# A graph network on one core: the cell writes of the adjacency move into the dense stage, beside its first pass, and the nodes are laid out anew

## The chip, the cores and the metric

One core of one Trainium2 chip runs one program. The metric is the time of one execution on the device, in microseconds (us).

## What is computed

12500 nodes with 48 features, 200000 edges sorted by their destination `dst`, and four graph layers, each added to its input and normalised over the features:

```python
x = layernorm(x + L0(x, edge_weight1, src, dst))         # softmax over each node's edges, weighted sum, elu
x = layernorm(x + L1(x, edge_index, edge_attr_40, ...))  # gated messages, summed at src
x = layernorm(x + L2(x, ...))                            # two GraphConv: segment_sum(x[src], dst) @ w_rel + x @ w_root + b
x = layernorm(x + L3(x, ...))                            # ChebConv with K = 4: three propagations
```

L2 and L3 need five sums over the same graph. They are the five passes of the dense stage below.

## The kernel before, in words

The nodes are padded to 12544 = 128 partitions x 98 blocks (`NB`). Node n lies in partition n // 98, block n % 98, in SBUF and in the tables alike. The edges come in 1568 chunks (`CHUNKS`) of 128.

- `setup` (L184) loads the inputs through the one queue of SyncE (SP), X first, over 127 partitions and then the last one, then the small weights, then the edge lists. VectorE waits for all node inputs (L256 is the load helper), then for the edges, and works out per edge its place in the chunk, its place in the adjacency (`cell_at`) and the like, in passes over 128 x 1664 tiles (L406 on). POOL gathers the embeddings.
- `gather_pass` (L638) is layer 0: POOL gathers the source rows of each chunk (L685), 1568 indirect DMAs.
- `rank_nodes`, `rank_rows`, `nodes0` and `rank_table` finish layer 0. `final_cells` (L1118) fixes the number of each cell. From here `put_cells` (L1132) may write cells: for each chunk one indirect DMA of POOL writes 128 bytes to 128 places of the adjacency `adj` (L1138). `CELL_PARTS` says how many chunks go out beside which stage: 88 in `nodes0`, 24 in `rank_table`, 1306 in `rest_of_cells` (L1145, a block in which nothing else is done), 84 in `nodes1`, 66 in `project`.
- `edge_pass` is layer 1, `nodes1` its end. It doesn't need the adjacency.
- `project` (L1162) multiplies X by the first GraphConv's weights, 7 blocks in a round: turned by TensorE, copied by ScalarE, multiplied, and taken by six VectorE operations of 336 columns each into `xps[0]` (three bf16 parts of each number) and `T`.
- `dense_stage` (L1247): the adjacency is 14 groups (`AG`) of 1024 columns, in bytes. A pass (`q`, 0 to 4) goes over the groups, a group over 14 tiles (`NT`) of 7 blocks (`TB`). A tile is loaded by SP (L1335, 896 KB, four buffers), cast to bf16 by VectorE (4 blocks, L1663) and ScalarE (3 blocks, L1372), and multiplied by TensorE in 56 matmuls (L1422). At the end of a group VectorE takes the sums from PSUM (`take`, L1471). Groups 0 and 1 hold partial sums of runs, one column per chunk: they are turned, summed by a scan (L1482), turned back, scattered to `btab` by 13 indirect DMAs of POOL (L1734) and read again piece by piece (L1709). The nodes of group g are worked on while group g + 1 runs (`lagged`). In pass 0 that is `conv1`: sums plus `T`, relu, turn, multiply by `wc2`, three bf16 parts into `xps[1]`, and the new `T`. The last group's nodes are done beside the first group of the next pass. A column belongs to a block n % 98, so each group needs cells of all chunks.
- At the end SP stores blocks 0 to 79 over 127 partitions (L1344), a rest (L1345), and the last 18 blocks when VectorE is done (L1347).

The order inside each engine is written out by hand, with semaphores between engines. Where a wait is for the cells of `put_cells`, POOL makes it at the end of that block.

Of the kernel before, what the change touches and what calls it, by code (L numbers as in the profile page):

```python
# [72 lines left out]
def gnn(nc, a, out):  # L73
    ROLES.clear()
    ctx = ExitStack()
    with ctx:
# [36 lines left out]
        cell_n = sb("cell_n", [P, CHUNKS], U8)  # L113
        cells_put = [ctx.enter_context(nc.semaphore(f"cells_put{i}")) for i in range(UG)]
# [48 lines left out]
        rest_of_cells(nc, L)  # L163
# [16 lines left out]
LAST_P = N // NB  # L180
LAST_B = N - LAST_P * NB


def setup(nc, a, L):  # L184
# [4 lines left out]
    with ExitStack() as c:  # L189
# [26 lines left out]
        z_i = sb("z_i", [P, NB], I32)  # L216
        EP = sb("EP", [P, NB, 2 * GE])
# [24 lines left out]
        s_z = sem("s_z")  # L242
        s_at = sem("s_at")
# [7 lines left out]
        def _(sp):  # L251
            n = [0]

            def ld(dst, src):
                n[0] += 16
                sp.dma_start(dst, src).then_inc(s_ld if "all" in done else s_nodes, 16)  # L256

            sp.wait_ge(s_ms, 1)
            for tile, name in ((X, "x"), (mult, "node_vec"), (z_i, "node_type_119")):
                v = a[name]  # L260
                if name == "x":
                    ld(tile[0:LAST_P, :, :], v[0:LAST_P * NB, :].rearrange("(p b) d -> p b d", b=NB))
                    ld(tile[LAST_P:LAST_P + 1, 0:LAST_B, :], v[LAST_P * NB:N, :].rearrange("(p b) d -> p b d", p=1))
                else:
                    ld(tile[0:LAST_P, :], v[0:LAST_P * NB].rearrange("(p b) -> p b", b=NB))
                    ld(tile[LAST_P:LAST_P + 1, 0:LAST_B], v[LAST_P * NB:N].rearrange("(p b) -> p b", p=1))
# [14 lines left out]
            done["all"], n[0] = n[0], 0  # L281
            with nc.allow_non_contiguous_dma(reason="one element per chunk"):
                for tile, name in ((s_i, "src"), (d_i, "dst"), (LG, "edge_weight1"), (DIST, "edge_weight")):
                    v = a[name].rearrange("e o -> (e o)") if name == "edge_weight1" else a[name]
                    ld(tile[:, 0:FT, :], v[0:FT * P * P].rearrange("(k q p) -> q k p", q=P, p=P))
                    ld(tile[0:FR, FT, :], v[FT * P * P:FULL * P].rearrange("(q p) -> q p", p=P))
                    ld(tile[FR:FR + 1, FT, 0:REST], v[FULL * P:E].rearrange("(q p) -> q p", q=1))

                before = a["dst"][0:FULL * P].rearrange("(c p) -> c p", p=P)[:, P - 1:P]
                after = a["dst"][0:FULL * P].rearrange("(c p) -> c p", p=P)[:, 0:1]  # L290
                ld(pl_i[1:P, 0:1], before[0:P - 1, :])
                ld(pl_i[:, 1:FT], before[P - 1:P * FT - 1, :].rearrange("(k q) o -> q (k o)", q=P))
                ld(pl_i[0:FR + 1, FT:FT + 1], before[P * FT - 1:P * FT + FR, :])
                ld(nf_i[:, 0:FT], after[1:P * FT + 1, :].rearrange("(k q) o -> q (k o)", q=P))
                ld(nf_i[0:FR - 1, FT:FT + 1], after[P * FT + 1:P * FT + FR, :])
                ld(nf_i[FR - 1:FR, FT:FT + 1], a["dst"][FULL * P:FULL * P + 1].rearrange("(q p) -> q p", q=1))
            done["edges"] = n[0]
# [17 lines left out]
            sp.wait_ge(s_nodes, done["all"])  # L315
# [11 lines left out]
        def _(pool):  # L327
# [13 lines left out]
            pool.wait_ge(s_nodes, done["all"])  # L341
# [9 lines left out]
        def _(dve):  # L351
# [35 lines left out]

            small(emb[:], embT[:], GE, TYPES)
# [4 lines left out]
            V3.memset(col[5][:], 0.0).then_inc(s_tt, 1)  # L393
            small(w1[:], g("w1T")[:], 2 * R, 2 * D)
# [41 lines left out]
            to_cols(S, g("src_i")[:])  # L436
# [4 lines left out]
            to_cols(Q, g("loc_ns")[:, 0:CHUNKS])  # L441

# [7 lines left out]
            v(V3.tensor_scalar(Q[:], Dd[:], 1.0 / NB, 0.5 / NB - 0.5, ALU.mult, ALU.add))  # L450
            v(V3.tensor_scalar(Q[:], Q[:], ROUND, None, ALU.add))
            v(V3.tensor_scalar(Q[:], Q[:], -ROUND, None, ALU.add))
            v(V3.scalar_tensor_tensor(out=PR[:], in0=Q[:], scalar=-float(NB), in1=Dd[:], op0=ALU.mult, op1=ALU.add))
            v(V3.tensor_scalar(wrap, PR[:], NB - 2 * CB + BC - 0.5, -float(NB), ALU.is_ge, ALU.mult))
            v(V3.tensor_tensor(PR[:], PR[:], wrap, ALU.add))
            v(V3.scalar_tensor_tensor(out=PR[:], in0=PR[:], scalar=float(P), in1=Q[:], op0=ALU.mult, op1=ALU.add))
# [19 lines left out]
            v(V3.scalar_tensor_tensor(out=Q[:].rearrange("p k q -> p (k q)"), in0=Dd[:].rearrange("p k q -> p (k q)"),  # L476
# [55 lines left out]
            to_row(run[0], rows[0])  # L532
            v(V3.memset(rows[3], -1.0))
# [12 lines left out]
            v(V3.tensor_tensor(run[0][:], run[0][:], run[1][:], ALU.subtract))  # L546
# [50 lines left out]
        def _(act):  # L597
# [289 lines left out]
def rank_rows(nc, L, name, mat, K, W, table):  # L887

    arena, node_idx = L["arena"], L["node_idx"]
    with ExitStack() as c:  # L890
# [58 lines left out]
        def _(pool):  # L949
# [1132 lines left out]
```

## Time and profile before

| | us |
|---|---|
| median of 3 runs (lowest, highest) | 11532.26 (11527.49, 11548.81) |
| the profiled execution's own time | 11529.5 |
| its span in the trace | 11527.9 |
| busy in it: TensorE, VectorE, ScalarE, POOL | 7876.8, 5589.0, 3357.7, 6133.4 |

Times in the rows are in us from the start of the span, unless marked ns. PE is TensorE, PEld its weight loads, DVE VectorE, ACT ScalarE, POOL GpSimd, SP SyncE, and SPq and the like an engine's queue. In a timeline row stand start, duration, engine, line, operation, output <- input, and in brackets how long the engine had been idle and what ended it. PEclk is the granted clock of TensorE as a share of full speed, and the DMA share is that of sixteen engines.

### The profile page before, as it was taken

Reading aid. Unit: us, or ns where it says so; the run is one execution under the profiler, and the core shown is the slowest. Engines: PE = TensorE matmul, PEld = TensorE weight load, DVE = VectorE, ACT = ScalarE, POOL = GpSimd, SP = SyncE. Lnnn points to the kernel's source line nnn. Section 1 sums busy time; section 2 is a strip of 40 time slices with the busy share of each in tenths; the row PEclk is TensorE's granted clock in tenths of the full one; section 3 lists DMA queues with packets and bytes.
Section 4 is the critical chain, followed back from the end, with each engine's and each line's share of the span. In section 5 each row is a group of like instructions: output and inputs, shape, how many; then the busy total and the mean of one; then the engine's idle time right before and its main releaser. Section 6 shows DMA issues by size and latency. Waiting matters only on the chain. (4 is left out here: it accounts for less than half of the span.)

```text
span 11527.9 us, 233818 instructions
## 1 busy us (share of the span) xinstructions
PE 7876.8 (68%) x80213; PEld 7270.4 (63%) x80213; DVE 5589.0 (48%) x10853; ACT 3357.7 (29%) x3448; POOL 6133.4 (53%) x5184
## 2 busy tenths in 40 slices
PE   1566666640000000999999999928999999999997
PEld 1455555540000000888888888818999999999997
DVE  4555555521000000444444444446777777777775
ACT  0000000000000000111111111106776767777775
POOL 4577777757777776888888888871001010010100
PEclk8677777755555555666666666659999999999998
DMA  3545454425100000555555555516777778878785
GB/s 92 96 136 137 137 137 136 135 54 29 8 0 0 0 0 6 59 56 56 56 57 56 56 56 56 53 37 223 253 253 238 235 237 270 275 259 268 260 271 194
DMA packets 1476881, 1423.17 MB, mean 123 GB/s; under 512 B 1253705, under 2 KB 1263201, under 8 KB 1475456
## 3 DMA queue, kind: packets, MB, share of 16 engines
q1 hardware_dynamic: 1131760, 1276.22, 38.7%
q0 software_dynamic: 344592, 138.92, 12.3%
q8 instruction: 452, 7.41, 0.3%
q14 instruction: 77, 0.63, 0.0%
HBM read 1129.10 MB, written 285.46 MB: 123 GB/s over the span
## 5 line engine op out<-in xcount | busy, mean ns | idle before, releaser
L1422 PE MATMUL ds_sums<-xp,ds_cnt 128*128 128x144 bf16 x54880 | 3465.7, 227 | 111.7 <-DVE ds_cnt L1663 46.5
L1422 PEld LDWEIGHTS ds_sums<-xp,ds_cnt 128*128 128x128 bf16 x54880 | 3447.6, 98 | 126.4 <-issue 106.7
L1372 ACT CAST ds_cnt<-ds_raw 128x3072 bf16<-128x3072 uint8 x980 | 2697.1, 2752 | 944.8 <-PE ds_sums L1422 890.4
L1858 POOL DMA_INDIRECT scat<-e_sums,e_sidx x1568 | 2434.3, 1552 | 509.5 <-issue 365.5
L1663 DVE CAST ds_cnt<-ds_raw 128x4096 bf16<-128x4096 uint8 x980 | 2250.9, 2297 | 868.2 <-PE ds_sums L1422 746.7
L1138 POOL DMA_INDIRECT adj<-cell_n,cell_at x1568 | 1605.3, 1024 | 532.4 <-issue 476.6
L1912 PE MATMUL e_p_l<-id_b,e_part 128*128 128x128 bf16 x1568 | 460.2, 299 | 2031.1 <-ACT e_part L1872 2031.1
L685 POOL DMA_INDIRECT p_rows<-tab_in,src_i x1568 | 1504.8, 960 | 568.4 <-issue 476.7
L1912 PEld LDWEIGHTS e_p_l<-id_b,e_part 128*128 128x128 bf16 x1568 | 244.8, 156 | 2032.0 <-issue 2031.2
L1984 DVE MEMSET e_attr<- 128x640 f32 x1 | 0.6, 592 | 1940.5 <-PEq L1147 1940.5
L1709 POOL DMA_DIRECT2D ds_more<-btab x60 | 69.3, 1154 | 1459.9 <-DVE ds_ring L1530 801.7
L2011 DVE TENSOR_SCALAR e_later<-e_sums,first_max,spare_id 128x4 f32<-128x4 f32 x392 | 116.8, 298 | 1450.4 <-DMA scat<-e_sums,e_sidx 1450.4
L1941 PEld LDWEIGHTS e_p_r<-e_wrow,e_hotT 128*128 128x128 f32 x3136 | 628.6, 288 | 150.3 <-issue 116.5
L779 DVE TENSOR_TENSOR arena<-arena,p_win 50x128 f32 x1568 | 439.0, 280 | 524.7 <-issue 353.8
L804 PE MATMUL p_spread<-ident,p_key 128*128 128x128 f32 x3136 | 670.9, 380 | 5.0 <-ACT p_key L717 5.0
L1941 PE MATMUL e_p_r<-e_wrow,e_hotT 128*128 128x81 f32 x3136 | 644.6, 374 | 25.3 <-DVE e_hotT L1997 17.7
L1896 ACT COPY e_sums<-e_p_m 128x208 f32<-128x208 f32 x392 | 130.2, 332 | 1818.2 <-DMA scat<-e_sums,e_sidx 1251.4
L804 PEld LDWEIGHTS p_spread<-ident,p_key 128*128 128x128 f32 x3136 | 576.8, 275 | 116.8 <-issue 116.8
L1872 ACT COPY e_part<-parts 128x12 bf16 (+1 forms) x392 | 73.3, 187 | 1951.4 <-PEq L1147 1951.4
L815 PE MATMUL p_win<-p_hot,p_msg 128*50 128x128 f32 x3136 | 589.6, 351 | 51.9 <-DVE p_msg L754 16.9
L727 ACT COPY tmp_room<-p_found 128x8 f32 (+1 forms) x392 | 64.8, 165 | 1841.1 <-PE p_found L793 1841.1
L1951 PEld LDWEIGHTS e_p_m<-e_msg,e_eq 128*128 128x128 f32 x3136 | 572.4, 272 | 17.0 <-issue 7.7
(357 smaller groups left out, 9616.1 us busy)
## 6 DMA issues: line engine op xcount, KB each, us to landing
ds_raw<-adj SPq DMA_DIRECT2D x980, 896.0 KB, 4.6
adj<-OUT SPq DMA_DIRECT2D x392, 448.0 KB
e_wrow<-tab_rank SPq DMA_DIRECT2D x1568, 40.5 KB
e_attr<-in_edge_attr_dram SPq DMA_DIRECT2D x195, 160.0 KB
p_rows<-tab_in,src_i POOLq DMA_INDIRECT x1568
emb_edge<-p_rows SPq DMA_DIRECT2D x392, 64.0 KB
adj<-cell_n,cell_at POOLq DMA_INDIRECT x1568, 2.1
e_es<-emb_edge SPq DMA_DIRECT2D x196, 128.0 KB
```

The costliest lines, as they stand in the source:

```text
L685: nc.gpsimd.indirect_dma_start(out=rows[:, s, j, :], out_offset=None, in_=table[:, :], in_offset=bass.IndirectOffsetOnAxis(ap=src_i[:, g * ...
L779: nc.vector.tensor_tensor(into, into, win[0:M, s % 2, j, :], ALU.add).then_inc(s_acc, 1)
L804: ins = nc.tensor.matmul(spread[b][:, j, :], key[:, b, j:j + 1].to_broadcast([P, P]), L["ident"][:], start=True, stop=True)
L815: ins = nc.tensor.matmul(win[0:M, b, j, :], msg[:, b, j, :], hot[:, b, j, :], start=True, stop=True)
L1138: nc.gpsimd.indirect_dma_start(out=cells[:, :], out_offset=bass.IndirectOffsetOnAxis(ap=L["cell_at"][:, c:c + 1], axis=0), in_=L["cell_n"] ...
L1372: nc.scalar.copy(cnt[:, n % 2, TD:TB, :], raw[:, n % ABUF, TD:TB, :]).then_inc(s_ca, 1)
L1422: ins = nc.tensor.matmul(sums[:, j, (k - 3 * j) * XW:(k - 3 * j + 1) * XW], cnt[:, n % 2, b, k * P:(k + 1) * P], xp[:, t * TB + b, :], sta ...
L1663: V.tensor_copy(cnt[:, n % 2, 0:TD, :], raw[:, n % ABUF, 0:TD, :]).then_inc(s_cd, 1)
L1858: nc.gpsimd.indirect_dma_start(out=L["scat"][j][:, :], out_offset=bass.IndirectOffsetOnAxis(ap=sidx[:, s, j:j + 1], axis=0), in_=sums[:, s ...
L1912: nc.tensor.matmul(p_l[:, j, :], part[:, b, j, 0:1].to_broadcast([P, P]), L["id_b"][:], start=True, stop=True)
L1941: ins = nc.tensor.matmul(p_r[b][:, j, :], hotT[:, j, :], wrow[:, sl, j, :], start=True, stop=True)
L1951: ins = nc.tensor.matmul(p_m[:, j, :], eq[:, (s - 1) % 2, j, :], msg[:, j, :], start=True, stop=True)
```

## The change

Node n now lies in partition n % 128, block n // 128, in SBUF. The DRAM tables keep their form (row = partition x 98 + block), so source and destination numbers are converted in `setup` (`S`, `RD`). Since the edges are sorted by destination, the cells of one group of columns come from neighbouring chunks.

- `rest_of_cells` is gone. `CELL_PARTS` is (88, 24, 0, 84, 60). The other 1312 chunks are written by POOL at the start of the dense stage, in 82 granules of 16, each announced by `s_prog` once it has landed, one granule behind the issue.
- The first pass takes its groups in the order 2 to 13, 0, 1. SP waits before each group for the number of granules that it needs (`need`, counted in `final_cells`).
- In the first eleven groups (`ACT_ONLY`) ScalarE casts all seven blocks of a tile. In the last three VectorE takes four again.
- The nodes of the first pass are no longer worked on beside it. VectorE only adds the sums to `T`. After the pass come the sums of the runs, and then conv1 slab by slab (7 blocks), each ahead of its tile in the first group of the second pass.
- `setup` loads the edges first, then the weights. X is loaded through ScalarE's queue over 128 partitions, `node_vec` and `node_type` over 97 rows and then turned by TensorE.
- The stores at the end go over 128 partitions.

```diff
+CELL_PARTS = (88, 24, 0, 84, 60)
+AHEAD = sum(CELL_PARTS)
+GRAN = 16
+GRANS = (CHUNKS - AHEAD) // GRAN
+PASS0 = tuple(range(2, AG)) + (0, 1)
+ACT_ONLY = AG - 3
+E0_PARTS, E0_READ, E0_STEPS = 4, 6, 7
@@ gnn
-        rest_of_cells(nc, L)
@@ setup, SP
             sp.wait_ge(s_ms, 1)
-            for tile, name in ((X, "x"), (mult, "node_vec"), (z_i, "node_type_119")):
...
+            load_edges(ld)
...
+            for tile, name in ((mult_r, "node_vec"), (z_r, "node_type_119")):
+                ld(tile[0:WHOLE, :], a[name][0:WHOLE * P].rearrange("(b p) -> b p", p=P))
+                ld(tile[WHOLE:NB, 0:PART], a[name][WHOLE * P:N].rearrange("(b p) -> b p", b=1))
@@ setup, VectorE
+            v(V3.tensor_scalar(Q[:], S[:], 1.0 / P, 0.5 / P - 0.5, ALU.mult, ALU.add))
+            v(V3.tensor_scalar(Q[:], Q[:], ROUND, None, ALU.add))
+            v(V3.tensor_scalar(Q[:], Q[:], -ROUND, None, ALU.add))
+            v(V3.tensor_scalar(S[:], S[:], float(NB), None, ALU.mult))
+            v(V3.scalar_tensor_tensor(out=S[:], in0=Q[:], scalar=1.0 - float(NB * P), in1=S[:], op0=ALU.mult, op1=ALU.add))
...
+            v(V3.scalar_tensor_tensor(out=RD[:], in0=PR[:], scalar=float(NB), in1=Q[:], op0=ALU.mult, op1=ALU.add))
@@ setup, ScalarE
+            act.dma_start(X[:, 0:WHOLE, :], a["x"][0:WHOLE * P, :].rearrange("(b p) d -> p b d", p=P)).then_inc(s_x, 16)
+            act.dma_start(X[0:PART, WHOLE, :], a["x"][WHOLE * P:N, :]).then_inc(s_x, 16)
@@ final_cells
+    for g in range(AG - 2):
+        bound = float(min((g + 1) * CB, NB - 2 * CB + BC) * P)
+        v(V.tensor_scalar(ahead[:, g, :], L["step_dst"][:], bound, None, ALU.is_lt))
+    v(V.tensor_reduce(reach, ahead, AX.X, ALU.add))
+    v(V.tensor_scalar(L["need"][:], reach, 1.0, None, ALU.max))
@@ dense_stage, SP
+            for i, g in enumerate(PASS0):
+                if 2 <= g < AG:
+                    granules = sp.value_load(L["need"][0:1, g - 2:g - 1], min_val=1, max_val=GRANS)
+                    sp.wait_ge(s_prog, granules)
+                else:
+                    sp.wait_ge(s_prog, -(-(min((g + 1) * AW, CHUNKS) - AHEAD) // GRAN))
+                for t in range(NT):
...
+                    sp.dma_start(raw[:, n % ABUF, :, :], cells[:, g, t * TB:(t + 1) * TB, :]).then_inc(s_in[n % ABUF], 16)
...
-            sp.dma_start(real[:, 0:early, :], T[0:LAST_P, 0:early, :]).then_inc(s_out, 16)
+            sp.dma_start(real[:, 0:early, :], T[:, 0:early, :]).then_inc(s_out, 16)
             sp.wait_ge(s_v, steps_before(PASSES, 2))
-            sp.dma_start(real[:, early:NB, :], T[0:LAST_P, early:NB, :]).then_inc(s_out, 16)
+            sp.dma_start(real[:, early:WHOLE, :], T[:, early:WHOLE, :]).then_inc(s_out, 16)
+            sp.dma_start(out[WHOLE * P:N, :], T[0:PART, WHOLE, :]).then_inc(s_out, 16)
@@ dense_stage, ScalarE
+                    at = 0 if i < ACT_ONLY else TD
+                    nc.scalar.copy(cnt[:, n % 2, at:TB, :], raw[:, n % ABUF, at:TB, :]).then_inc(s_ca, 1)
@@ dense_stage, TensorE, in each tile of the second pass's first group
+                        if t + 1 < NT:
+                            multiply0(t + 1)
+                        if t + 2 < NT:
+                            turn0(t + 2)
+                        pe.wait_ge(s_e0, t * E0_STEPS + E0_PARTS)
@@ dense_stage, VectorE
+            def take0(i):
...
+                take(0, i, 0, ring[:, g % 2, 0:CB, :])
...
+                V.tensor_tensor(T[:, k, :], T[:, k, :], ring[:, g % 2, 0:k.stop - k.start, :], ALU.add).then_inc(s_acc0, 1)
+            def add0(i):
...
+                V.tensor_tensor(ring[:, i % 2, 0:TB, :], more0[:, i % 2, :, :], T[:, i * TB:(i + 1) * TB, :],
+                                ALU.add).then_inc(s_add0, 1)
+            def finish0(i):
...
+                v(V.tensor_copy(xp[:, k, 0:D], y))
+                v(V.tensor_tensor(r, y, xp[:, k, 0:D], ALU.subtract))
+                v(V.tensor_copy(xp[:, k, D:2 * D], r))
+                v(V.tensor_tensor(xp[:, k, 2 * D:3 * D], r, xp[:, k, D:2 * D], ALU.subtract))
+                v(V.tensor_tensor(r, y, loops[:, k].rearrange("p (b o) -> p b o", o=1).to_broadcast([P, TB, D]), ALU.mult))
+                v(V.tensor_tensor(r, r, z, ALU.add))
+                v(V.tensor_tensor(T[:, k, :], r, X[:, k, :], ALU.add))
...
+            for i, g in enumerate(PASS0):
...
+                    if i >= ACT_ONLY:
+                        cast_waits(dve, 0, i, 0, t)
+                        V.tensor_copy(cnt[:, n % 2, 0:TD, :], raw[:, n % ABUF, 0:TD, :]).then_inc(s_cd, 1)
+                    if t == 0 and i:
+                        take0(i - 1)
...
+            take0(AG - 1)
...
+            run_sums(0, 3)
+            run_sums(0, 6)
@@ dense_stage, POOL
+            def granule_done(i):
+                for h in range(2):
+                    pool.wait_ge(s_cell[2 * (i % 2) + h], 16 * (GRAN // 2) * (i // 2 + 1))
+                pool.sem_inc(s_prog, 1)
+            for i in range(GRANS):
+                for k in range(GRAN):
+                    c = AHEAD + i * GRAN + k
+                    nc.gpsimd.indirect_dma_start(
+                        out=late[:, :], out_offset=bass.IndirectOffsetOnAxis(ap=L["cell_at"][:, c:c + 1], axis=0),
+                        in_=L["cell_n"][:, c:c + 1], in_offset=None).then_inc(s_cell[2 * (i % 2) + k % 2], 16)
+                if i:
+                    granule_done(i - 1)
+            granule_done(GRANS - 1)
```

## Rows read from the trace of the kernel before

**Rows 1.** stretches: us, then PE, PEld, DVE, ACT, POOL busy, PEclk, DMA share, GB/s

```profile
24.00:114.00 90.00, 0.00 (x0) 0.00 (x0) 0.00 (x0) 0.00 (x0) 0.00 (x0) 1.00 0.06 27
394.00:2388.00 1994.00, 1327.12 (x7840) 1104.41 (x7840) 1134.59 (x3136) 127.20 (x784) 1504.76 (x1568) 0.73 0.50 135
2913.00:4575.00 1662.00, 0.00 (x0) 0.00 (x0) 0.00 (x0) 0.00 (x0) 1264.30 (x1306) 0.50 0.02 0
7829.00:8557.00 728.00, 722.34 (x11241) 718.79 (x11242) 535.44 (x376) 548.60 (x208) 44.65 (x25) 1.00 0.77 254
...
11460.00:11528.00 68.00, 0.00 (x0) 0.00 (x0) 0.00 (x0) 0.00 (x0) 0.00 (x0) 0.50 0.06 26
```

**Rows 2.** timeline, POOL and ScalarE around the block of cell writes

```profile
2912.96 0.97 POOL L1138 DMA_INDIRECT adj<-cell_n,cell_at  x1 [20.12 <-PEq L1147]
...
4574.27 0.97 POOL L1138 DMA_INDIRECT adj<-cell_n,cell_at  x1 [0.30 <-issue]
4584.77 0.30 ACT L1872 COPY e_part<-parts 128x12 bf16<-128x12 bf16 x2 [1951.38 <-PEq L1147]
```

**Rows 3.** page, costliest groups: busy us, mean ns, idle before them

```profile
L1422 PE MATMUL ds_sums<-xp,ds_cnt 128*128 128x144 bf16 x54880 | 3465.7, 227 | 111.7 <-DVE ds_cnt L1663 46.5
...
L1372 ACT CAST ds_cnt<-ds_raw 128x3072 bf16<-128x3072 uint8 x980 | 2697.1, 2752 | 944.8 <-PE ds_sums L1422 890.4
...
L1663 DVE CAST ds_cnt<-ds_raw 128x4096 bf16<-128x4096 uint8 x980 | 2250.9, 2297 | 868.2 <-PE ds_sums L1422 746.7
```

**Rows 4.** timeline, VectorE and POOL in nodes1

```profile
7604.85 5.06 DVE L1108 TENSOR_TENSOR OUT<-OUT,bet 128x4704 f32<-128x4704 f32 x1
7605.96 4.79 POOL L1138 DMA_INDIRECT adj<-cell_n,cell_at  x1 [0.30 <-issue]
```

**Rows 5.** timeline, the dense stage's first load and first matmul

```profile
7822.02 26.02 SPq L1335 DMA_DIRECT2D ds_raw<-adj  x10
...
7829.41 20.79 PE L1422 MATMUL ds_sums<-xp,ds_cnt 128*128 128x144 bf16 x310 [41.37 <-ACT ds_cnt L1372]
```

**Rows 6.** timeline, sums of the runs and their scatter in the first pass

```profile
7935.70 1.58 PE L1434 MATMUL ds_aux<-ident,ds_first 128*48 128x128 f32 x13
...
7938.17 3.60 DVE L1482 TENSOR_TENSOR_SCAN ds_xT<-ds_same,ds_aux 48x1664 f32<-48x1664 bf16 x1
...
7951.77 1.00 POOL L1734 DMA_INDIRECT btab<-ds_send,run_idx  x1 [128.67 <-DVE ds_send L1489]
...
7963.41 2.64 POOL L1734 DMA_INDIRECT btab<-ds_send,run_idx  x1 [0.31 <-issue]
...
7980.36 0.96 POOL L1734 DMA_INDIRECT btab<-ds_send,run_idx  x1 [0.30 <-issue]
7980.42 2.75 ACT L1372 CAST ds_cnt<-ds_raw 128x3072 bf16<-128x3072 uint8 x1 [0.75 <-PE ds_sums L1422]
...
7988.87 0.56 DVE L1530 TENSOR_TENSOR ds_ring<-ds_ring,ds_more 128x384 f32<-128x384 f32 x1 [5.46 <-DMA ds_more<-btab]
```

**Rows 7.** timeline, VectorE in project, one round to the next

```profile
7714.08 0.51 DVE L1156 CAST xp<-j_prod 128x336 bf16<-128x336 f32 x1 [3.52 <-PE j_prod L1223]
...
7720.81 0.51 DVE L1156 CAST xp<-j_prod 128x336 bf16<-128x336 f32 x1 [3.52 <-PE j_prod L1223]
```

**Rows 8.** timeline, VectorE taking the second pass's first group

```profile
8610.39 1.69 DVE L1471 TENSOR_REDUCE ds_first<-ds_sums 128x144 f32<-128x432 f32 x3
```

**Rows 9.** timeline, VectorE starting on the edges

```profile
142.24 1.03 DVE L406 CAST S<-s_i 128x1664 f32<-128x1664 int32 x1 [9.36 <-DMA nf_i<-in_dst_dram]
```

**Rows 10.** DMA issues, 140:340 and 2560:2745, KB each, us to landing

```profile
tab_in<-X SPq DMA_DIRECT2D x1, 2352.0 KB, 22.5
...
tab_dst<-tmp_room SPq DMA_DIRECT2D x1, 2352.0 KB, 49.1
```

**Rows 11.** timeline, the last VectorE operation

```profile
11457.21 0.66 DVE L1547 TENSOR_TENSOR T<-ds_ring,ds_root 128x480 f32<-128x480 f32 x1
```

**Rows 12.** one line of the code, L1138, the cell writes

```profile
DMA to landing us min/median/max: 2.1/2.1/39.9
```

More of the change, by code:

```diff
@@ L280, in _ @@
             ld(g("wc3")[:].rearrange("i (k o) -> i k o", k=4), a["L3_gnn_weight"].rearrange("k i o -> i k o"))
[L281 to L297, printed above, removed]
+            done["all"] = n[0]
             sp.wait_ge(s_tt, 1)
@@ L1300, in walk @@
         def walk(engine, group):
-            for q in range(PASSES):
+            for q in range(1, PASSES):
                 for g in range(4):
@@ new lines, in turn0, with multiply0 @@
+            def turn0(i):
+                pe.wait_ge(s_add0, i + 1)
+                if i:
+                    pe.wait_ge(s_xT0, i)
+                nc.tensor.nop(nofuse=True)
+                for r in range(TB):
+                    ins = nc.tensor.transpose(flat[0:D, r * P:(r + 1) * P], ring[:, i % 2, r, :], ident[:])
+                ins.then_inc(s_turn0, 1)
+            def multiply0(i):
+                pe.wait_ge(s_xT0, i + 1)
+                if i:
+                    pe.wait_ge(s_e0, (i - 1) * E0_STEPS + E0_READ)
+                nc.tensor.nop(nofuse=True)
+                for r in range(TB):
+                    ins = nc.tensor.matmul(mult0[:, r, 0:2 * D], xT[:, r * P:(r + 1) * P], L["wc2"][:], start=True, stop=True)
+                ins.then_inc(s_prod0, 1)
@@ new lines, in tile @@
+            def tile(n, t, xp, take_at):
+                for j in range(3):
+                    if t == 0 and take_at is not None:
+                        pe.wait_ge(s_take, take_at + j)
+                    for b in range(TB):
+                        for k in range(3 * j, min(3 * j + 3, CB)):
+                            ins = nc.tensor.matmul(
+                                sums[:, j, (k - 3 * j) * XW:(k - 3 * j + 1) * XW],
+                                cnt[:, n % 2, b, k * P:(k + 1) * P], xp[:, t * TB + b, :],
+                                start=(t == 0 and b == 0 and k == 3 * j), stop=(t == NT - 1 and b == TB - 1),
+                                skip_group_check=True)
+                    if t == NT - 1 and j < 2:
+                        ins.then_inc(s_bank, 1)
+                ins.then_inc(s_used, 1)
@@ L1445, in group @@
                     k, e, w = lag
-                    if k == 0 and t == 3:
-                        turn(k, e, it, w, 3)
-                    if k == 0 and t == 6:
-                        multiply(k, e, it, w)
                     if k == 1 and t == 7:
@@ L1453, in group @@
                         multiply(k, e, it, w)
-            for q in range(PASSES):
+            for i, g in enumerate(PASS0):
+                for t in range(NT):
+                    n = i * NT + t
+                    if i >= ACT_ONLY:
+                        pe.wait_ge(s_cd, n + 1)
+                    pe.wait_ge(s_ca, n + 1)
+                    nc.tensor.nop(nofuse=True)
+                    tile(n, t, xps[0], 3 * i - 2 if i else None)
+            turn_runs(0)
+            turn_back(0)
+            turn0(0)
+            multiply0(0)
+            turn0(1)
+            for q in range(1, PASSES):
                 for g in range(AG):
@@ L1460, in _, with take @@
             V = nc.vector
-            def take(q, g, it):
-                into = first[:, g * CB:(g + 1) * CB, :] if g < 2 else ring[:, g % 2, 0:CB, :]
+            def take(q, g, it, into=None):
+                if into is None:
+                    into = first[:, g * CB:(g + 1) * CB, :] if g < 2 else ring[:, g % 2, 0:CB, :]
                 for j in range(3):
@@ new lines, in _ @@
+            dve.sem_inc(s_cd, ACT_ONLY * NT)
+            for i, g in enumerate(PASS0):
+                for t in range(NT):
+                    n = i * NT + t
+                    if i >= ACT_ONLY:
+                        cast_waits(dve, 0, i, 0, t)
+                        V.tensor_copy(cnt[:, n % 2, 0:TD, :], raw[:, n % ABUF, 0:TD, :]).then_inc(s_cd, 1)
+                    if t == 0 and i:
+                        take0(i - 1)
+                    if i < 2:
+                        k = slice(t * TB, (t + 1) * TB)
+                        to, bias = (T, L["l2b1"]) if i == 0 else (X, L["l2b2"])
+                        V.tensor_tensor(to[:, k, :], to[:, k, :], bias[:].rearrange("p (o d) -> p o d", o=1)
+                                        .to_broadcast([P, TB, D]), ALU.add).then_inc(s_pre, 1)
@@ L1705, in piece @@
                 k = slice(lo, lo + w) if isinstance(lo, int) else bass.ds(lo, w)
-                if not (q == 0 and e == 2):
+                if not (q == 1 and e == 2):
                     pool.wait_ge(s_v, at + (1 - STEPS_OF[q] if e > 2 else 0))
```

286 lines of the change are left out of this document (165 added, 121 removed).

## The prediction

> **What bounds the kernel now.** I read the stages first. Between 2913 and 4575 us only POOL works: TensorE, VectorE and ScalarE are at zero, and the DMA engines are busy for 2% of the time [rows 1]. The timeline shows that this stretch is one chain of 1306 cell writes, 2912.96 to 4574.27, 1.273 us from one to the next, and that the edge pass does its first work at 4584.77 [rows 2]. The first dense pass, 7829 to 8557, is the opposite: TensorE has something running for 722 of 728 us, POOL for 45 [rows 1]. It cannot start earlier because it reads the adjacency that those writes make. Its tiles are paced by TensorE: 3465.7 us for 980 tiles is 3.54 us a tile, while the two casts of a tile take 2.75 (ScalarE, three blocks of seven) and 2.30 us (VectorE, four blocks) side by side [rows 3]. Two other stretches are nearly idle: 24 to 114 us and 11460 to 11528 us, both with a DMA share of 0.06, one engine of sixteen, at 27 GB/s [rows 1].
>
> **Term 1, the block of cell writes goes.** 4584.77 less 2912.96 is 1672 us. About 5 us of entering and leaving a block stay (the gap behind the last write is 10.5, and both ends bound it: 0 to 10). I take -1667 (-1672 to -1662).
>
> **Term 2, the writes come back beside the first pass.** 1312 writes are now in the dense stage. With the new node order (block = node // 128, nodes sorted by destination) a group of eight blocks holds 8 x 128 nodes x 16 edges = 16384 edges, 128 chunks or 8 granules of 16 writes. 256 chunks are in before, so the groups in processing order wait for about 1, 1, 9, 17 ... 73 granules, and the twelfth for 79. A granule costs 16 x 1.273 = 20.4 us, so a group is released every 163 us. ScalarE alone needs, by proportion from its cast, 2.752 x 7/3 = 6.42 us a tile and 14 x 6.42 = 90 us a group [rows 3], and TensorE's 3.54 lie under it, even at half clock (7.1 us a tile, 99 a group). So the writes set the pace, not the slower cast. What covers that cast is 163 against 90.
>
> The twelfth group is released when 80 granules are issued (one is issued before the last is announced): 1280 x 1.273 = 1629 us. VectorE's forty small additions (28 bias, 12 sums) each have two inputs in SBUF. A like operation of 5.06 us held a cell write for 4.79 us [rows 4], so I add their length, 28 x 0.5 + 12 x 0.55 = 20 us at most and 0 at least; I take 12, as many will meet POOL's own gaps. The Trainium skill (SBUF — State Buffer, Who interferes with whom) says that such an operation contends with GpSimd's reads but infers that descriptor generation needs the write side and so is not stalled. By that inference the 12 would be 0 and the sum 12 us less; the row speaks against it.
>
> Then the old start: 7.4 us from the first load issued to the first matmul [rows 5], 42 tiles (twelfth to fourteenth group) at 3.54 = 149. In these tiles VectorE casts again and stretches the last 32 writes: beside its casts one takes 2.64 us and thirteen came at a pitch of (7980.36 - 7951.77) / 12 = 2.38 [rows 6]. 32 x 2.38 = 76 us, and the fourteenth group is wanted only 99 us in: hidden, with 23 us to spare. The pass ends 1629 + 12 + 7 + 149 = 1797 us into the stage.
>
> What was hidden under later tiles is now bare, between the passes: sums of the runs, their scatter, conv1. From rows 6: turning 1.6, scan 3.6, turning back and copies about 3 (estimate), thirteen writes without VectorE's casts 13 x 1.27 = 16.5, from the last write to the addition of the loaded piece 8.5 (7980.36 to 7988.87); before it about 2 for taking the sums, behind it about 7 for turn, relu, multiply and four VectorE steps of 0.51 [rows 7]. Together 42 (35 to 55). Then the fourteen tiles of the second pass's first group each carry one slab of conv1: VectorE's cast 2.3, seven steps at 0.54 (the 0.51 of rows 7 and the gap) 3.8, one addition 0.55, waits 0.4: 7.1 us a tile against 6.73 for the like loop of project [rows 7], 98 us in all (94 to 110), where a group took about 52.
>
> So the second group of pass two begins at 1797 + 42 + 98 = 1937 us. Before, it began at 8610.39, 788 after the first load [rows 5, 8]. Term 2 is +1149 (+1115 to +1200).
>
> **Term 3, the start.** The load of X goes over 127 partitions, on one engine, and SP's queue stands behind it until 114; the edge work on VectorE begins at 142.24 [rows 1, 9]. Now the edges are first in that queue, and X goes by ScalarE's queue over 128 partitions. What followed the X stall, 114 to 142, is 28 us; with X's 12,500 short rows beside it I put the start at 70 (58 to 100). An equal number of rows of 192 bytes was stored in 22.5 us, another, at an odd pitch, in 49.1 [rows 10]; the first is nearer, as these rows are aligned alike. That is -72 (-84 to -42). Added in the chain: six passes over 1664 columns, 1.03 us each or up to twice that [rows 9], 8 us. Term 3 is -64. final_cells gains fourteen one-partition operations of about 0.2: +3.
>
> **Term 4, the end.** The last VectorE step ends at 11457.9 [rows 11], then 70 us of one-engine storing [rows 1]. The stores now go over 128 partitions. 22.5 us per 12,544 rows gives 18 for the early store, issued before VectorE ends, and 4 for the last 2260, with 6 for issue and completion: end at 11470, -58 (-45 by the 49.1 row, -62). The Trainium skill (DMA: Bandwidth & Descriptors, How many engines) lets a transfer use the largest number up to 16 that divides its outer sizes, 16 for 128 and 1 for 127; its Specifications ask for 512 bytes or more for full rate, against these 192-byte rows. By the second alone terms 3 and 4 would shrink; no row of a sixteen-engine load of such rows is here.
>
> **Sum.** -1667 + 1149 - 64 + 3 - 58 = -637. The span of 11527.9 becomes 10891; the execution's own time is 1.6 above its span, and the median of the runs 2.8 above that: 10895.
>
> **Rivals.**
> A: slower. ScalarE's casts or the raw loads hold POOL as VectorE's casts do. Then 1280 writes at 2.38 instead of 1.273 cost +1417: 12312. It decides from 0.50 us a write, 1.77 in all. Against it: the write at 7980.36 took 0.96 us although ScalarE's cast of 2.75 began at 7980.42 [rows 6], and the 1568 gathers of 394 to 2388 came every 1.272 us beside a DMA share of 0.50 [rows 1]. For it: no row has POOL beside 917 KB loads for long. 3%. The same mechanism in part (0.1 to 0.3 us a write) gives 11020 to 11280: 7%.
> B: the cell writes land late. POOL announces a granule only when it has landed, one granule behind, so a landing over 20.4 us stops it. Median 2.1, worst 39.9 [rows 12]. Bursts of four loads last some 14 us: no stop. At 39.9 each time, 82 x 19.5 = +1600. 1%. The Trainium skill (DMA: Bandwidth & Descriptors, Queues, rings and completion order) has an engine switch between queues at each packet, which would keep the landings short.
> C: the change does not do what it says; the groups are released only at the end. Then 11 x 90 us stand behind the writes: +980, 11880. Seven groups late is break-even. The sorted destinations speak against it. 2%.
> D: the one-engine stalls stay, or short rows cost as much. 122 us are not gained: 11017. 9%.
> E: the forecast, with POOL at the 1.26 to 1.273 pitch: 78%, and its own range 10850 to 10975.
>
> **How the numbers follow.** The likeliest gives 10895. The bounds of the terms give 10845 to 10980; to leave out no more than two in ten the range reaches into D: 10840 to 11000. Only A, B and C in full can end above 11532; a measurement of this kernel tells 0.2% (23 us) from no change. Faster 0.95, same 0.01, slower 0.04.
>
> **What would show it.** The profile after should show: the edge pass about 1730 us earlier; cell writes at 1.27 us beside ScalarE casts of about 6.3; ScalarE idle between groups, ended by loads; three groups at 3.5 us a tile; a bare stretch of about 42 us; fourteen tiles of about 7; a last store of a few us. A pitch above 1.35 or ScalarE busy without a break makes the prediction wrong.

## The result, and the profile after

The kernel after takes **10831.88 us** (median of 4 runs, 10823.11 to 10835.91), the kernel before on the same chip 11534.88. The ratio is 0.9388 (95% interval 0.9372 to 0.9404): 6.1% faster, where 10895 in 10840 to 11000 was forecast. The profiled execution took 10823.11 us, its span is 10821.5. The two traces differ by 706.4 us, the forecast was 637.

The windows of the trace after, with the columns of [rows 1]: the loads at the start, the first three groups, the next eight, groups twelve and thirteen with the wait behind them, the fourteenth, the bare stretch, the first group of the second pass, the end.

```profile
24.00:62.00 38.00, 0.00 (x0) 0.00 (x0) 0.00 (x0) 1.28 (x1) 0.00 (x0) 1.00 0.76 155
6050.00:6340.00 290.00, 178.30 (x2352) 171.79 (x2352) 17.05 (x38) 255.00 (x42) 219.87 (x231) 0.84 0.43 135
6340.00:7651.00 1311.00, 480.88 (x6272) 463.40 (x6272) 16.50 (x30) 680.58 (x112) 994.48 (x1039) 0.71 0.25 79
7651.00:7785.00 134.00, 101.69 (x1568) 101.16 (x1568) 68.44 (x36) 76.96 (x28) 87.40 (x45) 0.88 0.65 193
7785.00:7846.00 61.00, 51.20 (x784) 51.01 (x784) 34.73 (x19) 38.43 (x14) 0.00 (x0) 0.89 0.81 273
7846.00:7886.00 40.00, 10.09 (x56) 8.12 (x57) 11.93 (x15) 2.97 (x3) 16.64 (x17) 0.55 0.09 25
7886.00:7973.00 87.00, 84.80 (x1050) 80.62 (x1049) 82.22 (x119) 49.61 (x27) 18.79 (x10) 0.97 0.52 169
10818.00:10821.00 3.00, 0.00 (x0) 0.00 (x0) 0.00 (x0) 0.00 (x0) 0.00 (x0) 0.50 0.71 145
```

Set the first and the last beside the first and the last of [rows 1]: the DMA share is 0.76 and 0.71 where it was 0.06. Between 6340 and 7651 POOL is busy for 994 of 1311 us with 1039 writes, as it was in the block of before, and ScalarE's 680 us and TensorE's 481 lie inside it: the overlap is there.

The timeline of the trace after at its turning points: the edges, the last cell write ahead of the edge pass and the edge pass, the entry of the dense stage, ScalarE's casts group by group, the last writes, the end of the pass, the second pass, the end.

```profile
70.90 1.03 DVE L423 CAST S<-s_i 128x1664 f32<-128x1664 int32 x1
...
2824.81 0.96 POOL L1174 DMA_INDIRECT adj<-cell_n,cell_at  x1 [0.31 <-issue]
2842.68 0.30 ACT L2039 COPY e_part<-parts 128x12 bf16<-128x12 bf16 x2 [276.36 <-PEq L893]
...
6048.09 0.50 DVE L1261 TENSOR_TENSOR T<-j_rest,j_prod 128x336 f32<-128x336 f32 x1
6049.23 6.03 DVE L1818 TENSOR_TENSOR T<-T,l2b 128x336 f32<-128x336 f32 x14 [0.64 <-PEq L1194]
6050.48 1.00 POOL L1879 DMA_INDIRECT adj<-cell_n,cell_at  x1 [0.30 <-issue]
...
6565.11 12.23 ACT L1445 CAST ds_cnt<-ds_raw 128x7168 bf16<-128x7168 uint8 x2 [76.39 <-DMA ds_raw<-adj]
...
6726.79 85.06 ACT L1445 CAST ds_cnt<-ds_raw 128x7168 bf16<-128x7168 uint8 x14 [76.02 <-DMA ds_raw<-adj]
6888.22 85.03 ACT L1445 CAST ds_cnt<-ds_raw 128x7168 bf16<-128x7168 uint8 x14 [76.37 <-DMA ds_raw<-adj]
...
7651.44 176.79 SPq L1388 DMA_DIRECT2D ds_raw<-adj  x42
...
7749.16 2.65 POOL L1879 DMA_INDIRECT adj<-cell_n,cell_at  x1 [0.30 <-issue]
...
7791.92 5.41 ACT L1445 CAST ds_cnt<-ds_raw 128x3072 bf16<-128x3072 uint8 x2 [34.11 <-DMA ds_raw<-adj]
...
7972.96 1.48 DVE L1577 TENSOR_REDUCE ds_first<-ds_sums 128x144 f32<-128x432 f32 x3
...
10816.45 0.66 DVE L1645 TENSOR_TENSOR T<-ds_ring,ds_root 128x480 f32<-128x480 f32 x1
10817.57 1.38 SPq L1396 DMA_DIRECT2D out_dram<-T  x1
```

Two things in it were not in my sum. The dense stage begins 0.64 us after project's last VectorE step. And the fourteenth group is cast only at 7791.92, 34.11 us idle for a load, although the last write was issued at 7749.16.

The cell writes of the dense stage by one line of the code (duration of one in ns: least, median, most), until the twelfth group and from there on:

```profile
L1879 POOL DMA_INDIRECT adj<-cell_n,cell_at x1258: 954/958/1323, 6061.9 to 7649.1; - x180
...
L1879 POOL DMA_INDIRECT adj<-cell_n,cell_at x46: 954/2482/2967, 7649.1 to 7749.2; - x46
```

Beside ScalarE's casts a write takes 0.958 us, one every 1.263 (1587.2 us for 1257 steps). Beside VectorE's casts the median is 2.48.

Where the 706.4 us are, boundary by boundary (before, after, difference, forecast):

| stretch | before | after | diff. | forecast |
|---|---|---|---|---|
| start to the first gather | 394.8 | 330.5 | -64.3 | -64 |
| first gather to the last write ahead of the edge pass | 2497.1 | 2494.3 | -2.8 | +3 |
| from there to the edge pass | 1692.9 | 17.9 | -1675.0 | -1667 |
| edge pass and nodes1 | 3110.8 | 3110.3 | -0.5 | 0 |
| project to the dense stage's first work | 126.4 | 96.2 | -30.2 | 0 |
| to the take of the second pass's first group | 788.4 | 1923.7 | +1135.3 | +1149 |
| from there to the last VectorE step's end | 2847.5 | 2844.2 | -3.3 | 0 |
| the end | 70.0 | 4.4 | -65.6 | -58 |

So 69.4 us more than forecast came, and the largest piece, 30.2, from a stretch that I had put at nothing. In the trace of before, the timeline of that stretch shows the last cell write, the last step of project, the first load of the dense stage, and POOL:

```profile
7778.35 0.96 POOL L1138 DMA_INDIRECT adj<-cell_n,cell_at  x1 [0.30 <-issue]
...
7790.85 0.50 DVE L1233 TENSOR_TENSOR T<-j_rest,j_prod 128x336 f32<-128x336 f32 x1
7822.02 1.29 SPq L1335 DMA_DIRECT2D ds_raw<-adj  x3
7822.53 0.57 POOL L1697 DMA_DIRECT2D ds_same<-run_d  x1 [43.23 <-POOLq L1166]
```

POOL issues nothing for 43.23 us behind the last write, everything else is done by 7791.35, and the slowest landing of all cell writes took 39.9 us [rows 12]. In the kernel after the late load of the fourteenth group stands at the same place in the data: behind the last chunks. 200000 edges fill 1562.5 of the 1568 chunks. The last five chunks are padding, whose bytes go to spare places, c x 128 + p for edge p of chunk c: 128 places side by side. In the trace of before, the landings of the 1306 writes of the block and of the last three writes of all (L1138, duration of one in ns; the middle of the last three has no landing in the trace):

```profile
L1138 POOL DMA_INDIRECT adj<-cell_n,cell_at x1306: 965/969/986, 2913.0 to 4574.3; - x187
DMA to landing us min/median/max: 2.1/2.1/2.7
...
L1138 POOL DMA_INDIRECT adj<-cell_n,cell_at x3: 954/958/958, 7775.8 to 7778.3; - x3
DMA to landing us min/median/max: 37.7/38.8/39.9
```

The first two of the five landed after 28.5 and 38.4 us. **Theory 1:** such writes land late. **Theory 2:** whatever is written last lands late. **Theory 3:** it is the spare rows, or their neighbours, wherever one chunk's places lie.

### The profile page after: what moved, and what is told of

Same layout as the page of the kernel before. It is cut to its first block and busy times, and to the rows that moved or that the text cites. A ratio compares the mean times of both kernels' runs of the same rounds, so it can differ in the third digit from the quotient of the medians.

```text
span 10821.5 us, 232397 instructions
## 1 busy us (share of the span) xinstructions
PE 8015.4 (74%) x80215; PEld 7381.0 (68%) x80215; DVE 5254.4 (49%) x10728; ACT 3869.4 (36%) x3451; POOL 6148.5 (57%) x5186
## 5 line engine op out<-in xcount | busy, mean ns | idle before, releaser
L1507 PE MATMUL ds_sums<-xp,ds_cnt 128*128 128x144 bf16 x54880 | 3586.0, 230 | 1052.0 <-ACT ds_cnt L1445 919.8
L1507 PEld LDWEIGHTS ds_sums<-xp,ds_cnt 128*128 128x128 bf16 x54880 | 3546.4, 100 | 1089.6 <-issue 1021.3
L1421 ACT CAST ds_cnt<-ds_raw 128x3072 bf16<-128x3072 uint8 x784 | 2157.4, 2752 | 703.6 <-PE ds_sums L1507 700.5
L1741 DVE CAST ds_cnt<-ds_raw 128x4096 bf16<-128x4096 uint8 x784 | 1801.0, 2297 | 639.4 <-PE ds_sums L1507 582.7
L1879 POOL DMA_INDIRECT adj<-cell_n,cell_at x1312 | 1301.6, 992 | 400.1 <-issue 400.1
L1445 ACT CAST ds_cnt<-ds_raw 128x7168 bf16<-128x7168 uint8 (+1 forms) x196 | 1051.0, 5430 | 756.4 <-DMA ds_raw<-adj 722.3
L1577 DVE TENSOR_REDUCE ds_ring<-ds_sums 128x144 f32<-128x432 f32 x180 | 94.4, 553 | 1387.1 <-PE ds_sums L1507 1383.1
L2118 PE MATMUL e_p_m<-e_msg,e_eq 128*128 128x52 f32 x3136 | 556.3, 340 | 2.9 <-DVE e_msg L2218 2.2
```

The source lines that it names most:

```text
L1421: nc.scalar.copy(cnt[:, n % 2, TD:TB, :], raw[:, n % ABUF, TD:TB, :]).then_inc(s_ca, 1)
L1445: nc.scalar.copy(cnt[:, n % 2, at:TB, :], raw[:, n % ABUF, at:TB, :]).then_inc(s_ca, 1)
L1507: ins = nc.tensor.matmul(sums[:, j, (k - 3 * j) * XW:(k - 3 * j + 1) * XW], cnt[:, n % 2, b, k * P:(k + 1) * P], xp[:, t * TB + b, :], sta ...
L1741: V.tensor_copy(cnt[:, n % 2, 0:TD, :], raw[:, n % ABUF, 0:TD, :]).then_inc(s_cd, 1)
L1879: nc.gpsimd.indirect_dma_start(out=late[:, :], out_offset=bass.IndirectOffsetOnAxis(ap=L["cell_at"][:, c:c + 1], axis=0), in_=L["cell_n"][ ...
L2118: ins = nc.tensor.matmul(p_m[:, j, :], eq[:, (s - 1) % 2, j, :], msg[:, j, :], start=True, stop=True)
```

## The experiments

### The padding in the kernel before

```diff
-CELL_PARTS = (88, 24, CHUNKS - 262, 84, 66)
+CELL_PARTS = (88, 24, CHUNKS - 262, 84, 61)
```

> The kernel before, without the cell writes of the last five chunks, which hold padding only (CELL_PARTS ends in 61 instead of 66). In the trace of before the dense stage begins 30.7 us after VectorE's last step of project, and 43.2 us after POOL's last cell write; in the kernel after it begins 0.6 us after that step. Theory 1: the 128 bytes of a padding chunk go to 128 places side by side, and such writes land late. Then the last real write lands at once, the dense stage begins about 1 us after project's last step, and the time falls by 30 us, to about 11503. Theory 2: any last write lands that late, because nothing follows it. Then only five writes of 1.26 us are saved: 6 us, 11528.

Measured: 11493.24 us against 11524.03, ratio 0.9973 (0.9962 to 0.9984), 31 us less.

```diff
-            nc.gpsimd.iota(L["spare_at"], pattern=[[P, CHUNKS]], base=AFLAT, channel_multiplier=1)
+            nc.gpsimd.iota(L["spare_at"], pattern=[[1, CHUNKS]], base=AFLAT, channel_multiplier=CHUNKS)
```

> The kernel before, with all its writes, but the spare place of padding edge p of chunk c is p x 1568 + c instead of c x 128 + p: the 128 places of one chunk lie 1568 bytes apart. Theory 1 (places side by side land late): about 11503, as without the padding. Theory 3 (it is padding's place in the spare rows at all, or the neighbouring bytes of successive chunks): no change, 11532.

Measured: ratio 0.9971 (0.9960 to 0.9983), though all writes are made. The timeline of the first of the two, VectorE's last step of project and the entry of the dense stage:

```profile
7783.15 0.50 DVE L1233 TENSOR_TENSOR T<-j_rest,j_prod 128x336 f32<-128x336 f32 x1
7784.13 1.94 SPq L1335 DMA_DIRECT2D ds_raw<-adj  x4
7784.64 0.57 POOL L1697 DMA_DIRECT2D ds_same<-run_d  x1 [19.34 <-POOLq L1166]
```

The stage begins 0.5 us after the step, not 30.7. Theory 2 asked for 6 us and theory 3 for no change in the second kernel, so both fall. It is how close the 128 places of one write lie.

### The padding in the kernel after

```diff
-                for k in range(GRAN):
+                for k in range(GRAN if i < GRANS - 1 else GRAN - 5):
```

The last granule waits for five writes fewer.

> The kernel after, without the cell writes of the five chunks of padding (the last granule has 11 writes). In its trace the last cell write is issued at 7749, but the fourteenth group's first tile is cast only at 7791.92, 34.11 us idle for a load that waits for the last granule. Theory 1: the padding's writes hold the granule back, so the time falls by about 34 us to 10798. Theory 2 (any last granule lands late beside casts and loads): no change, at most 6 us for the five writes: 10826 to 10832.

> The kernel after, with all its writes and the spare places of one chunk 1568 bytes apart. Theory 1: the gap of 34 us before the fourteenth group goes, 10798 to 10805. Theory 3: no change, 10832. If a duplicate or padding place next to another chunk's place costs as well, something between.

Measured: 0.9351 (0.9335 to 0.9366) without the padding, 0.9351 (0.9335 to 0.9367) with spread places, against 0.9388. The timelines, ScalarE's first cast of the fourteenth group and the last cell write, first without the padding:

```profile
7743.15 0.96 POOL L1880 DMA_INDIRECT adj<-cell_n,cell_at  x1 [0.31 <-issue]
7762.10 2.75 ACT L1445 CAST ds_cnt<-ds_raw 128x3072 bf16<-128x3072 uint8 x1 [4.93 <-DMA ds_raw<-adj]
```

then with spread places:

```profile
7741.32 2.49 POOL L1879 DMA_INDIRECT adj<-cell_n,cell_at  x1 [0.30 <-issue]
7749.45 2.75 ACT L1445 CAST ds_cnt<-ds_raw 128x3072 bf16<-128x3072 uint8 x1 [1.82 <-DMA ds_raw<-adj]
```

The wait of 34.11 us is 4.93 and 1.82. From the stage's first write to this cast it is 1709.9 and 1706.9 us instead of 1741.4: 31.5 and 34.5 less, as theory 1 said. The ratios put it at 43 us less, by intervals that leave 26 us of room either way. The padding may also cost more than these 34: in a second trace of the kernel after (the last run below) the cast of this group comes 1751.7 us behind the first write, at 7800.48, and the last tile of the group before it waits too:

```profile
7771.56 2.75 ACT L1445 CAST ds_cnt<-ds_raw 128x3072 bf16<-128x3072 uint8 x1 [21.52 <-DMA ds_raw<-adj]
7800.48 5.41 ACT L1445 CAST ds_cnt<-ds_raw 128x3072 bf16<-128x3072 uint8 x2 [26.16 <-DMA ds_raw<-adj]
```

The load that the cast at 7771.56 waits for was issued at 7739.62, ahead of the last write at 7747.24. So loads under way beside the padding's writes came late as well. The kernel without these writes keeps some 5 us of wait. The last chunk that it writes is half padding, which led to the last experiment.

### What ScalarE alone is for

```diff
-ACT_ONLY = AG - 3
+ACT_ONLY = 0
```

VectorE's increment of `s_cd` by ACT_ONLY x NT is left out with it, here and in the next experiment.

> The kernel after with ACT_ONLY = 0: VectorE casts four of the seven blocks in all fourteen groups of the first pass. Theory 1 (VectorE's casts hold POOL, ScalarE's don't): in the trace of after, cell writes come every 1.262 us beside ScalarE's casts and every 2.33 to 2.39 us beside VectorE's in the last groups. A group is then cast in 49 us, in which 21 writes are issued instead of 39: 22 us lost in each of eleven groups, about 245 us in all, 11075. The rival, that the hold in the last groups comes of the faster loads, or that POOL has slack, gives 10832 or a little less.

Measured: 11083.44 us, ratio 0.9606 (0.9590 to 0.9622), 251 us over the kernel after (here and below: the difference of the ratios, to 0.9388, by 11534.9 us). The timeline, two casts of ScalarE as this kernel's fourth and fifth groups begin, and POOL beside the casts of the first of these:

```profile
6483.19 2.61 POOL L1878 DMA_INDIRECT adj<-cell_n,cell_at  x1 [0.30 <-issue]
6486.11 0.95 POOL L1878 DMA_INDIRECT adj<-cell_n,cell_at  x1 [0.31 <-issue]
6487.37 2.75 POOL L1878 DMA_INDIRECT adj<-cell_n,cell_at  x1 [0.30 <-issue]
...
6482.60 5.41 ACT L1445 CAST ds_cnt<-ds_raw 128x3072 bf16<-128x3072 uint8 x2 [135.21 <-DMA ds_raw<-adj]
6667.39 5.41 ACT L1445 CAST ds_cnt<-ds_raw 128x3072 bf16<-128x3072 uint8 x2 [133.98 <-DMA ds_raw<-adj]
```

A group now comes every 184.8 us instead of 161.6, though its casts are done sooner. The 23 us are the writes that VectorE's casts held.

### What the overlap is worth

```diff
-ACT_ONLY = AG - 3
+ACT_ONLY = 0
...
-                    sp.wait_ge(s_prog, granules)
+                    sp.wait_ge(s_prog, GRANS)
```

> The kernel after with ACT_ONLY = 0 and every group waiting for all 82 granules: the writes and the first pass stand one behind the other, and all else of the change stays. Theory 1: writes at 1.262 us end at 7706 of the trace, the padding lands 40 us later, then fourteen groups at 49 us: the pass ends at 8437 instead of 7846, 590 us later, 11422. So 590 of the 706 us between the two traces would be the overlap and the rest the start, the end and the padding. If the pass gained from something else than the overlap (the new order of the nodes, conv1 taken out of it), the loss is smaller: below 450 us, under 11280.

Measured: 11413.54 us, ratio 0.9898 (0.9882 to 0.9915), 588 us over the kernel after. So 588 of the 703 us of the result are the overlap. The other 115 are a little less than start and end brought (64.3 and 65.6). What else the change gains and costs, conv1 paid bare among it, nearly cancels. No run takes these parts from each other.

### The transfers over 127 partitions

```diff
-            sp.dma_start(real[:, 0:early, :], T[:, 0:early, :]).then_inc(s_out, 16)
+            sp.dma_start(real[0:P - 1, 0:early, :], T[0:P - 1, 0:early, :]).then_inc(s_out, 16)
+            sp.dma_start(real[P - 1:P, 0:early, :], T[P - 1:P, 0:early, :]).then_inc(s_out, 16)
```

> The kernel after with its early store at the end (blocks 0 to 79) split into partitions 0 to 126 and partition 127. Theory 1: over 127 partitions a transfer goes by one engine. The store of before took 70 us past the last VectorE step, in long rows; here the rows are of 192 bytes. At the same bytes per second the end grows from 4 to some 60 us, 10892; if one engine is bound by the number of rows (10160), more, up to sixteen times 22.5 us, 11150. Rival: the number of partitions doesn't matter and the short end comes of the new layout: 10832.

Measured: 10977.92 us, ratio 0.9518 (0.9502 to 0.9534), 0.0130 or 150 us over the kernel after. SP's queue at the end, by the timeline:

```profile
10797.85 0.34 SPq L1393 DMA_DIRECT2D out_dram<-T  x1
10798.25 168.51 SPq L1394 DMA_DIRECT2D out_dram<-T  x1
10966.81 0.58 SPq L1396 DMA_DIRECT2D out_dram<-T  x1
```

> The kernel after with X loaded first through SP's queue, as partitions 0 to 126 and then 127, and the edges behind it. Theory 1 (the one-engine load ahead of the edges was the stall of the start): VectorE's edge work begins later by at least the 64 us that it came forward, 10896 or more, and up to some 300 us if one engine is bound by the 12446 rows of 192 bytes. Rival: the queue doesn't hold the edges back, since transfers of one queue run beside each other: 10832 to 10845.

```diff
             sp.wait_ge(s_ms, 1)
+            xr = a["x"][0:WHOLE * P, :].rearrange("(b p) d -> p b d", p=P)
+            sp.dma_start(X[0:P - 1, 0:WHOLE, :], xr[0:P - 1]).then_inc(s_x, 16)
+            sp.dma_start(X[P - 1:P, 0:WHOLE, :], xr[P - 1:P]).then_inc(s_x, 16)
...
-            act.dma_start(X[:, 0:WHOLE, :], a["x"][0:WHOLE * P, :].rearrange("(b p) d -> p b d", p=P)).then_inc(s_x, 16)
```

Measured: 10960.68 us, ratio 0.9499 (0.9484 to 0.9515), 128 us over the kernel after. SP's queue and VectorE's first edge cast:

```profile
23.47 0.36 SPq L290 DMA_DIRECT2D X<-in_x_dram  x1
23.89 144.58 SPq L291 DMA_DIRECT2D X<-in_x_dram  x1
...
169.73 1.46 SPq L269 DMA_DIRECT2D s_i<-in_src_dram  x3
...
205.57 1.03 DVE L427 CAST S<-s_i 128x1664 f32<-128x1664 int32 x1
```

Both rivals fall: the queue does stand behind a transfer over 127 partitions (168.51 and 144.58 us until the entry behind it is through), and the edge work begins 134.7 us later (205.57 against 70.90). The rates show that on one engine the number of rows counts as well: 10160 rows of 192 bytes in 168.5 us are 16.6 ns a row or 12 GB/s, where the long rows of before went at 26 [rows 1]. With the new layout the old way to load and store would have cost more than it did before. The changes belong together.

### An order that hides more

Group 0 needs 48 granules only, yet it stands behind group 13. Here it goes between groups 8 and 9, and the padding isn't written. ScalarE is alone in thirteen groups, and in twelve in a second kernel:

```diff
-PASS0 = tuple(range(2, AG)) + (0, 1)
+PASS0 = tuple(range(2, 9)) + (0,) + tuple(range(9, AG)) + (1,)
...
-ACT_ONLY = AG - 3
+ACT_ONLY = 13
...
-                dve.wait_ge(s_acc0, i + 1)
+                dve.wait_ge(s_acc0, sum(1 for x in PASS0[:i + 1] if x >= 2))
```

> The kernel after without the padding's writes, with group 0 (which needs 48 granules) between groups 8 and 9 instead of behind group 13, and ScalarE alone in thirteen groups. ScalarE has 76 us free in each of these groups and needs 85, so it is 65 us late for group 9 and in time again for group 10. The 1307 writes, never held, end at 6050 + 1307 x 1.262 = 7700; group 13 is cast from 7656 to 7741, the last group from there to 7790, the pass ends at 7794 against 7817 without the padding's writes alone: about 23 us less, 10762. The rival, that ScalarE can't make good the 65 us, or that group 13 is released later, gives no gain or a loss: 10785 or more.

> As the kernel with the new order, but ScalarE alone in twelve groups: VectorE shares the casts of group 13, 7656 to 7705, and holds the writes meanwhile (21 instead of 39). The writes then end at about 7723, group 1 is released at about 7725 and cast from 7730 to 7779: the pass ends at 7783, 11 us before the kernel with thirteen groups, 10751. If the hold costs more than 22 us, or the last granule lands late again, no better than thirteen groups, 10762 or more.

Measured: 0.9339 (0.9324 to 0.9355) and 0.9337 (0.9321 to 0.9352). Against 0.9351 the intervals overlap, so the times alone decide nothing. By the traces, from the stage's first write to conv1's first relu, it is 1779.9 and 1776.2 us, where it was 1798.3 without the padding alone and 1827.5 in the kernel after: gains of 18 and 22, where 23 and 34 were expected. Why the first fell 5 us short stays open. In the second kernel, the last write and the last group's cast:

```profile
7726.80 0.96 POOL L1880 DMA_INDIRECT adj<-cell_n,cell_at  x1 [0.30 <-issue]
...
7741.69 5.40 ACT L1445 CAST ds_cnt<-ds_raw 128x3072 bf16<-128x3072 uint8 x2 [30.75 <-DMA ds_raw<-adj]
```

14 us lie between them, of which a load takes about 4.5 (in the trace of before, the first load is issued at 7822.02 and first cast at 7826.56).

The last two: the kernel with twelve groups and the spread places of the second experiment (the same edit of `spare_at`), and the kernel after again, unchanged, on the same chip.

> The kernel with the new order and twelve groups of ScalarE alone, without the five chunks of padding, and with the spare places of one chunk 1568 bytes apart. The last chunk written now is half padding (64 edges). In the kernel with the new order its load of the last group came some 9 us after the last write, in the kernel after with spread places 1 us. Theory 1: those 64 places side by side are the 9 us, and they go: 0.0008 less than its ratio of 0.9337, about 0.9329, and the load within 3 us of the last write. Rival: 9 us is what any last granule takes: load 9 us behind, 0.9337.

> The kernel after, unchanged, on the same chip as the one before it, to compare the two without the scatter between chips. Theory 1: 0.9388 as before, so that the best version is 55 to 65 us faster than it.

Measured: 10758.33 us, ratio 0.9325 (0.9313 to 0.9338), and 10819.95 us, 0.9378 (0.9365 to 0.9391). The first one's last write and last group:

```profile
7723.15 0.96 POOL L1880 DMA_INDIRECT adj<-cell_n,cell_at  x1 [0.30 <-issue]
...
7729.86 5.40 ACT L1445 CAST ds_cnt<-ds_raw 128x3072 bf16<-128x3072 uint8 x2 [23.10 <-DMA ds_raw<-adj]
```

The 14 us are 5.8, a load and little more: the 64 padding edges of chunk 1562 were the rest. This version is 61.6 us faster than the kernel after on the same chip, and 6.7% faster than the kernel before.

## Why the prediction was right or wrong

The time fell below the range, by 8 us. The overlap, the start and the end came as said; the sum missed mainly because the working of the change began too late in the trace, and term 2 came near its forecast by luck.

- **The step that failed: the dense stage was measured from its first load at 7822.02 [rows 5].** What lay between project's last step and that load was taken as staying. It was a wait of 30 us for the landing of padding, which moved with the last 1312 chunks into the dense stage. I had the number: 39.9 us, the slowest landing [rows 12], stands in rival B as a size, and I never asked which write it was. With these 30 us the sum is 10865, and a range of the same width, 10810 to 10970, holds the 10832. Spreading the places gives the same 31 us in the kernel before. The other 39 us of the miss are 14 in term 2, 8 in term 1, 8 in term 4, 6 between the first gather and the edge pass, and 4 in stretches put at nothing. This is not all of it: a sum that also followed the padding's wait to the fourteenth group would have put its 34 us back, and come to 10899. That these 34 are not seen in the total is the work of the 39 us that term 2 had too much in its first part.
- **Term 1** was -1675, not -1667. The entry into the edge pass waits 18 us behind the last write of rank_table, but the block of before had its own such entry, the 20.12 us idle in [rows 2], which I left out: 8 us.
- **Term 2** was +1135 for +1149, and that is two errors against each other. The twelfth group's first load came 1602 us into the stage and not 1641: it needed one granule fewer (20), the pitch was 1.263 and not 1.273 (13), and VectorE's short additions cost nothing (12), while the start of the first write (1.25) and the time from the granule's last write to the load (some 5) had not been counted (6). From there to the end of the pass it was 195 us for 156, mainly the 34.11 us in which the fourteenth group waited for the last granule. So the pass ended 1797 us in, exactly as forecast, for reasons that were not those of the forecast. The "23 us to spare" were gone before any landing: with the twelfth group released one granule earlier, 44 writes and not 32 were left behind its first load, and they took 100 us (7651.44 to 7751.81) where 76 were forecast. With spread places the wait that is left is 1.82 us; with the padding as it was, the landing stands bare. That is rival B in one granule, where I had looked for it in all 82 at 39.9 each. The bare stretch (39 for 42) and the first group of the second pass (88 for 98, 6.4 a tile for 7.1) were 13 us shorter.
- **The 3 us of final_cells** came as 4 (POOL waits 24.6 us there for 20.5), but the stretch around it was 7 us shorter for a cause that stays open.
- **Two slips that change nothing.** At half clock TensorE's 99 us a group would lie over ScalarE's 90 and not under; both lie under the 163. And the bounds of the terms add up to 10840 to 10994, not 10845 to 10980.
- **Rival A** (ScalarE's casts or the loads hold POOL) did not come: 0.958 us a write beside both. The run with both engines casting shows that the fear was about the right thing, only of the other engine: +251 us, where the prediction's pitches, 2.38 and 1.273, would have given about 250.
- **The 12 us for the additions** were set against the Trainium skill (SBUF — State Buffer, Who interferes with whom), by which they cost nothing. For these additions of 0.5 us the page was right: 1258 writes had a median of 0.958 and a longest of 1.32. For long ones it isn't: in the trace after, a TENSOR_TENSOR of 5.37 us in nodes1 has a cell write of 5.52 beside it, as in [rows 4].
- **Term 3** was -64.3 for -64, with the edges cast at 70.90, where 70 was said.
- **Term 4** was -65.6 for -58: the last stores cost 4.4 us and not 12. The Trainium skill (DMA: Bandwidth & Descriptors, How many engines) has 127 partitions go by one engine and 128 by sixteen, and the runs agree: back to 127, the store costs 150 us and the load 128. Rival D, that the stalls stay, was against this page and fell.
- **Rival C** did not come. Released only at the end, and with both engines casting, the kernel takes 588 us more.

## What to carry to other kernels

A change that moves work also moves the waits at both ends of where it was. Begin each term at the last instruction that is the same in both kernels, not at the first one of the new stage. Ask of every extreme in a view (the slowest landing) which instruction it was and who waited for it. And when a sum comes out right, compare its parts: an end at 1797 us was forecast and found, with 39 us too much in one part and 39 too little in another.

## What the runs showed of the hardware

- An indirect DMA that writes 128 single bytes to 128 places side by side lands late: 28.5 us for the first of five such writes, and 38.4, 39.9 and 37.7 for the three others whose landing the trace has. With the places 1568 bytes apart the last twelve writes landed after 2.1 to 2.9. The slowest landing of all 1568 is then 17.9, among the writes ahead of the edge pass, which landed late in the kernel before too (median 13.1). Why neighbours are slow (the same line of the memory, one engine behind the other) the runs don't tell.
- On one DMA engine a row of 192 bytes took 16.6 ns to store and, for X's 12319 rows in 144.6 us, 11.7 ns to load.
- VectorE held POOL's descriptors in casts of 2.29 us (a write then took up to 2.97) and in additions of 5 us (4.66 to 5.70 in nodes1 of the kernel after), but not in additions of 0.5 us (median 0.958), nor in a TENSOR_REDUCE of 5.05 us there, beside which the writes took 0.95 to 0.96.
